# Masking one-head diagonal score banks in VectorE's maximum instruction, and writing the batch loop of attention out

## The chip, the cores and the metric

The kernel runs on 1 core of a Trainium2 chip. The metric is device microseconds of one launch, the median of several runs; lower is better. The engines are TensorE (PE in the rows, its weight loads PEld), VectorE (DVE), ScalarE (ACT), GpSimd (POOL) and SyncE (SP, which only issues transfers here).

## The reference

A small transformer of four blocks on x of shape (4, 1024, 128): layer norm and causal attention with 16 heads of width 8, layer norm and a mixture of 8 experts, layer norm and full attention, layer norm and the same experts again, each added to x. What the change touches is the first attention:

```python
att = jnp.einsum('bhtd,bhsd->bhts', q, k) * scale
causal = jnp.tril(jnp.ones((T, T), dtype=bool))
att = jnp.where(causal, att, jnp.finfo(att.dtype).min)
att = jax.nn.softmax(att, axis=-1)
y = jnp.einsum('bhts,bhsd->bhtd', att, v)
```

## The kernel before

The stages follow each other, each a block of its own: `project` (pa), `attend` (aa, causal), `feed_forward` (fa), `project` (pb), `attend` (ab, not causal), `feed_forward` (fb). `attend` runs from 88 to 605 us (aa) and from 819 to 1565 us (ab) of the profiled execution.

`attend` works on a quad at a time: 4 heads of one batch, so 4 quads a batch and 16 in all. Scores are needed twice. First, with queries on the partitions, to find each query's maximum: TensorE writes them into one of three PSUM banks of `psA`, and VectorE takes the maximum of the bank (kind "max" of a step). Later, with keys on the partitions ("scores", four banks of `psB`), where the maximum is already part of the product; ScalarE takes the exponential, GpSimd zeroes what lies above the diagonal (`affine_select`), and "weigh" multiplies by the values into `psO`. The heads e = 0 and e = 1 use the lower and the upper 64 rows of TensorE.

The maxima of a quad are 40 units in the causal attention and 64 in the other (`max_units`). A unit is one bank: a tile of 128 queries against up to 512 keys, `n` of them; where n is at most 256 two heads share the bank (`pairs` = 2). In the causal attention the unit that holds the diagonal has `diagonal` set. Of the 40 units 24 are diagonal: 8 with two heads (n = 128 or 256) and 16 with one head (n = 384 or 512). Before the scores of a diagonal unit, two matmuls write the mask into the bank (line 1187, tiles `mask_bf` and `halves`), one over 128 columns for the lower and one over 64 columns for the upper half of the queries, and the scores (line 1193) are added to it. VectorE's `tensor_reduce` (line 1125) then reads the bank, and the maximum of the two halves of the keys, negated, is taken at the end of the quad (`neg_max`, line 1131).

Each engine walks the same written list of steps (`quad_steps`), which takes the maxima of the quads ahead (up to two) in between the scores and weighings of the present one. TensorE is in order: it waits for a free `psA` bank (`a_free`), for exponentials (`exp_done`), for GpSimd's masks (`masked`). `rounds` makes 17 rounds of these lists: one that starts, 12 for the first three batches, in a hardware loop of 3 iterations with 4 rounds each (line 930), and 4 for the last batch, in straight code. The fourth round of each iteration also projects the batch (`turn_batch`, `project`).

```python
quad(first, 0, 0)
with engine.Fori(0, BATCH - 1) as b:
    for r in range(1, QUADS + 1):
        quad(middle, b, r)
for r in range(1, QUADS + 1):
    quad(end, BATCH - 1, r)
```

Of the kernel before, what the change touches and what calls it, by code (L numbers as in the profile page):

```python
# [10 lines left out]
ALU = mybir.AluOpType  # L11
ACT = mybir.ActivationFunctionType
AX = mybir.AxisListType

P = 128
BATCH, T, C = 4, 1024, 128
# [4 lines left out]
CHUNK = 512  # L21
# [15 lines left out]
KB = T // P  # L37
HT = T // HEADS
VW = D + 1
NEG = -1.0e30  # L40
# [807 lines left out]
def attend(nc, outer, name, causal, X, next_norm, V, Q, K, qk_parts, stored, late_stores, loaded, w_out, bias_out,  # L848
           ident, ident_bf, halves, mask, x_dram, max_dram):

# [9 lines left out]
    with ExitStack() as ctx:  # L860
# [11 lines left out]
        maxima = sb("maxima", [P, 2, QUAD * KB, 2], F32)  # L872
# [18 lines left out]
        a_free = sem("a_free")  # L891
# [35 lines left out]
        def rounds(engine, quad):  # L927

            quad(first, 0, 0)
            with engine.Fori(0, BATCH - 1) as b:  # L930
                for r in range(1, QUADS + 1):
                    quad(middle, b, r)
            for r in range(1, QUADS + 1):
                quad(end, BATCH - 1, r)
# [169 lines left out]
        def _(dve):  # L1104
# [4 lines left out]
            def quad(rnd, b, r):  # L1109
# [3 lines left out]
                for step in rnd.plans[r]:  # L1113
# [7 lines left out]
                    if kind == "max":  # L1121
                        s = (r + step[1]) % 2
                        e, x, pairs, qt, half, n, _ = units[step[2]]
                        j = PAIRS * e + x
                        dve.tensor_reduce(  # L1125
                            maxima[:, s].rearrange("p (j t) h -> p j t h", t=KB)[:, j:j + pairs, qt, half:half + 1],
                            bank[:, 0:pairs * n].rearrange("p (x n) -> p x n", n=n), AX.X, ALU.max
                        ).then_inc(a_free, 1)
                        if step[2] == len(units) - 1:
# [31 lines left out]
        def _(pe):  # L1161
# [3 lines left out]
            def quad(rnd, b, r):  # L1165
                use = unit = diag = 0
                turned = {}
                for step in rnd.plans[r]:
# [7 lines left out]
                    if kind == "max":  # L1176
# [4 lines left out]
                        e, x, pairs, qt, half, n, diagonal = units[k]  # L1181
                        if diagonal:

                            rows = slice(HALF_ROWS * e, HALF_ROWS * (e + 1))
                            to = bank[:, 0:pairs * n].rearrange("p (x n) -> p x n", n=n)
                            for low, columns in ((True, P), (False, HALF_ROWS)):
                                pe.matmul(to[:, :, n - columns:n],  # L1187
                                          halves[rows, HALF_ROWS:HALF_ROWS + P] if low else halves[rows, 0:P],
                                          mask[rows, 0 if low else 1, P - columns:P].unsqueeze(1)
                                          .broadcast_to([HALF_ROWS, pairs, columns]),  # L1190
                                          start=low, stop=False, skip_group_check=True)
                        for xx in range(pairs):
                            mm = pe.matmul(bank[:, xx * n:(xx + 1) * n], span(Q[q], 0, e, x + xx, P * qt, P),  # L1193
                                           span(K[q], 0, e, x + xx, CHUNK * half, n),
                                           start=not diagonal and xx == 0, stop=xx == pairs - 1,
                                           skip_group_check=True)
# [78 lines left out]
def layer(nc, x, w_qkv, w_proj, wq_t, bq, wk_t, bk, wv_t, bv, wo_t, bo, rot_cos, rot_sin, router_t, w1, w2,  # L1275
# [7 lines left out]
    with ExitStack() as ctx:  # L1283
        def sb(n, shape, dt=F32):
            return ctx.enter_context(nc.sbuf_tensor(n, shape, dt))
# [9 lines left out]
        mask = sb("mask", [P, 2, P])  # L1295
        mask_bf = sb("mask_bf", [P, 2, P], BF16)
        wqkv = sb("wqkv", [P, 3 * C])
        turned = sb("turned_w", [P, 2, HEADS, D])
# [33 lines left out]
        def load_x(first, last):  # L1332
# [15 lines left out]
                      (wb[:, 3, :], wo_t), (bv_sb[:, :], bv), (bo_sb[:, :], bo)] + [  # L1348

                      (mask[HALF_ROWS * e:HALF_ROWS * (e + 1), n, :], causal_mask[HALF_ROWS * n:HALF_ROWS * (n + 1), :])  # L1350
                      for e in range(2) for n in range(2)] + [
# [24 lines left out]
        def prepare_rest(dve):  # L1376
            dve.wait_ge(*arrived[4])
            dve.tensor_copy(ident_bf[:, :], ident[:, :]).then_inc(prepared, 1)
            dve.tensor_copy(mask_bf[:, :, :], mask[:, :, :]).then_inc(prepared, 1)
            dve.memset(halves[:, :], 0.0).then_inc(prepared, 1)  # L1380


            dve.tensor_tensor(squares[:, :], cols[:, 2:4], cols[:, 2:4], ALU.mult).then_inc(prepared, 1)
            dve.wait_ge(prepared, 9)
            for e in range(2):
                rows = slice(HALF_ROWS * e, HALF_ROWS * (e + 1))
                dve.tensor_copy(halves[rows, HALF_ROWS:P], ident[rows, rows]).then_inc(prepared, 1)
            dve.tensor_tensor(gains[:, 0:1], squares[:, 0:1], squares[:, 1:2], ALU.add).then_inc(prepared, 1)
            dve.wait_ge(prepared, 12)
            dve.tensor_tensor(gains[:, 1:2], gains[:, 0:1], cols[:, 0:1], ALU.mult).then_inc(prepared, 1)  # L1390
# [18 lines left out]
        def first_loads(qk, loaded, causal):  # L1409
            def early(sp, n):  # L1410
# [13 lines left out]
        attend(nc, ctx, "aa", True, X, norms["fa"], V, Q, K, qk_a, stored_a, late_a, loaded_a, wproj[:, :], None,  # L1424
               ident[:, :], ident_bf[:, :], halves, mask_bf, None, max_dram)
        feed_forward(nc, ctx, "fa", X, norms["fa"], norms["pb"], experts, ident[:, :], None)
# [4 lines left out]
        attend(nc, ctx, "ab", False, X, norms["fb"], V, Q, K, qk_b, stored_b, late_b, loaded_b, wb[:, 3, :],  # L1431
               bo_sb[:, :], ident[:, :], ident_bf[:, :], halves, mask_bf, x_dram, max_dram)

# [70 lines left out]
```

## Time and profile before

| | |
|---|---|
| median of 3 runs (lowest to highest) | 1706.08 us (1703.55 to 1707.14) |
| the profiled execution's own time | 1707.62 us |
| its span, first to last instruction | 1705.9 us |
| busy: TensorE, VectorE, ScalarE, GpSimd | 1561.9, 1373.4, 1139.8, 308.7 us |
| mean granted clock of TensorE (1 is full speed) | 0.943 |

The time beside the span is 1.7 us. A busy TensorE is not TensorE at its peak: matmuls are pipelined, and the recorded 0.38 us of a matmul with 512 columns overlaps those of its neighbours. VectorE's instructions overlap too, a little: the next one can start before the recorded end of the last.

### The profile page before, as it was taken

What the parts mean: (1) busy time and instruction counts of PE and PEld (TensorE: products, weight loads), DVE (VectorE), ACT (ScalarE), POOL (GpSimd) and SP (SyncE); (2) the same over time, 40 slices, a digit from 0 to 9 for tenths busy, and PEclk for the clock granted to TensorE, in tenths of its full rate; (3) what the DMA queues carried; (4) which work ended last, traced back from release to release, by engine and by line L of the source; (5) the groups of instructions that cost most, each with busy time, mean ns of one, the idle gap of its engine ahead of it and who ended that gap; (6) DMA issues with size and microseconds to landing.
All of it is one profiled execution on the core that took longest, in us unless ns stands there. A gap on an engine that the chain in (4) does not pass through costs nothing. (4 is left out here: it accounts for less than half of the span.)

```text
span 1705.9 us, 41979 instructions
## 1 busy us (share of the span) xinstructions
PE 1561.9 (92%) x12160; PEld 683.6 (40%) x12160; DVE 1373.4 (81%) x3197; ACT 1139.8 (67%) x2360; POOL 308.7 (18%) x785
## 2 busy tenths in 40 slices
PE   5589998998999989984799999899989999998998
PEld 3334443443444357752123333233323333323766
DVE  6698887886888358884899999899989999942787
ACT  4417765765767767763058787688768877886776
POOL 5613333332332411133002000000000000000110
PEclk9859999998999999987579999999999999999999
DMA  5420111111111000017901111111110111000000
GB/s 151 142 67 31 40 51 33 52 39 34 55 35 32 3 1 1 0 28 120 171 14 30 31 31 31 33 30 31 31 32 24 33 33 23 12 2 1 13 19 19
DMA packets 100933, 66.36 MB, mean 39 GB/s; under 512 B 62728, under 2 KB 85512, under 8 KB 100704
## 3 DMA queue, kind: packets, MB, share of 16 engines
q1 hardware_dynamic: 100704, 63.60, 15.6%
q8 instruction: 108, 1.77, 0.4%
q14 instruction: 121, 0.99, 0.2%
HBM read 46.00 MB, written 17.56 MB: 37 GB/s over the span
## 5 line engine op out<-in xcount | busy, mean ns | idle before, releaser
L1125 DVE TENSOR_REDUCE ab_maxima<-ab_psA 128x1 f32<-128x512 f32 x1024 | 632.4, 682 | 19.3 <-PE ab_psA L1193 17.1
L1097 ACT ACTIVATE ab_weights<-ab_psB 128x512 f32<-128x512 f32 x1024 | 527.7, 604 | 143.8 <-PE ab_psB L1238 143.7
L1097 ACT ACTIVATE aa_weights<-aa_psB 128x512 f32<-128x512 f32 (+3 forms) x768 | 314.8, 501 | 149.7 <-PE aa_psB L1238 149.6
L1125 DVE TENSOR_REDUCE aa_maxima<-aa_psA 128x1 f32<-128x512 f32 (+3 forms) x640 | 366.1, 630 | 50.5 <-PE aa_psA L1193 49.4
L1193 PE MATMUL ab_psA<-K,Q 64*128 64x512 bf16 x1024 | 271.3, 405 | 23.2 <-DVE ab_maxima L1106 20.5
L1261 PE MATMUL ab_psO<-ab_weights,ab_values 128*9 128x512 f32 x2048 | 270.2, 600 | 9.1 <-issue 8.7
L1238 PE MATMUL ab_psB<-Q,K 64*128 64x512 bf16 x2048 | 275.6, 380 | 0.5
L1193 PEld LDWEIGHTS ab_psA<-K,Q 64*128 64x128 bf16 x1024 | 77.4, 94 | 311.3 <-DVE ab_maxima L1125 258.6
L1043 POOL TENSOR_SCALAR_AFFINE_SELECT aa_weights<-aa_weights 128x128 f32<-128x128 f32 x512 | 141.1, 292 | 303.0 <-ACT aa_weights L1097 293.7
L1193 PE MATMUL aa_psA<-K,Q 64*128 64x512 bf16 (+3 forms) x768 | 192.3, 347 | 0.8 <-DVE aa_maxima L1125 0.4
L1238 PE MATMUL aa_psB<-Q,K 64*128 64x512 bf16 (+3 forms) x1536 | 190.4, 329 | 1.5 <-ACT aa_weights L1097 0.2
L1261 PE MATMUL aa_psO<-aa_weights,aa_values 128*9 128x512 f32 (+3 forms) x1536 | 161.0, 491 | 27.5 <-POOL aa_weights L1043 18.1
L1238 PEld LDWEIGHTS ab_psB<-Q,K 64*128 64x128 bf16 x2048 | 122.0, 94 | 85.0 <-ACT ab_weights L1097 21.8
L1238 PEld LDWEIGHTS aa_psB<-Q,K 64*128 64x128 bf16 x1536 | 88.7, 95 | 60.3 <-ACT aa_weights L1097 33.4
L1187 PE MATMUL aa_psA<-mask_bf,halves 64*128 64x128 bf16 (+2 forms) x768 | 95.9, 228 | 16.8 <-DVE aa_maxima L1106 14.3
L1193 PEld LDWEIGHTS aa_psA<-K,Q 64*128 64x128 bf16 x768 | 64.9, 99 | 64.6 <-DVE aa_maxima L1125 50.1
L1020 POOL CAST ab_max_parts<-ab_neg_max 128x32 bf16<-128x32 f32 x16 | 3.4, 209 | 480.6 <-DVE ab_neg_max L1131 480.6
L672 DVE SCALAR_TENSOR_TENSOR X<-fb_psY,fb_weight,X 128x128 f32 (+1 forms) x256 | 72.0, 344 | 22.7 <-PE fb_psY L706 21.4
L672 DVE SCALAR_TENSOR_TENSOR X<-fa_psY,fa_weight,X 128x128 f32 (+1 forms) x256 | 72.1, 344 | 20.1 <-PE fa_psY L706 18.8
L1187 PEld LDWEIGHTS aa_psA<-mask_bf,halves 64*128 64x128 bf16 x768 | 50.8, 96 | 78.6 <-DVE aa_maxima L1125 47.4
L706 PEld LDWEIGHTS fb_psY<-w_sb,fb_hidden 128*128 128x128 f32 x512 | 65.8, 191 | 37.6 <-DVE X L672 15.3
L706 PEld LDWEIGHTS fa_psY<-w_sb,fa_hidden 128*128 128x128 f32 x512 | 65.6, 191 | 37.9 <-DVE X L672 16.1
(150 smaller groups left out, 1447.8 us busy)
## 6 DMA issues: line engine op xcount, KB each, us to landing
Q<-q_parts_b SPq DMA_DIRECT2D x288, 32.0 KB
K<-k_parts_b SPq DMA_DIRECT2D x288, 32.0 KB
Q<-q_parts_a SPq DMA_DIRECT2D x64, 96.0 KB
K<-k_parts_a SPq DMA_DIRECT2D x64, 96.0 KB
q_parts_a<-qk_split SPq DMA_DIRECT2D x24, 128.0 KB, 2.5
k_parts_a<-qk_split SPq DMA_DIRECT2D x24, 128.0 KB, 2.4
q_parts_b<-qk_split SPq DMA_DIRECT2D x24, 128.0 KB, 2.9
k_parts_b<-qk_split SPq DMA_DIRECT2D x24, 128.0 KB, 3.1
```

Source lines behind the costliest of these rows:

```text
L672: dve.scalar_tensor_tensor(x, psY[:, e % YS, flat(u)], weight[:, k % 2, u, e:e + 1], x, ALU.mult, ALU.add).then_inc(added, 1)
L706: mm = pe.matmul(psY[:, n % YS, flat(u)], hidden[:, n % HS, flat(u)], W["w2"][:, n % E, :], start=True, stop=True)
L1020: pool.tensor_copy(max_parts[:, s, 0, :], neg_max[:, s, :]).then_inc(max_step, 1)
L1043: pool.affine_select(out=w, in_=w, pattern=[[1, P]], compare_op=ALU.is_ge, fill=0.0, base=0, channel_multiplier=-1).then_inc(masked, 1)
L1097: act.activation(weights[:, weight_slot(unit), 0:n], psB[:, unit % SCORE_SLOTS, 0:n], ACT.Exp, scale=SCALE).then_inc(exp_done, 1)
L1125: dve.tensor_reduce(maxima[:, s].rearrange("p (j t) h -> p j t h", t=KB)[:, j:j + pairs, qt, half:half + 1], bank[:, 0:pairs * n].rearrang ...
L1187: pe.matmul(to[:, :, n - columns:n], halves[rows, HALF_ROWS:HALF_ROWS + P] if low else halves[rows, 0:P], mask[rows, 0 if low else 1, P - ...
L1193: mm = pe.matmul(bank[:, xx * n:(xx + 1) * n], span(Q[q], 0, e, x + xx, P * qt, P), span(K[q], 0, e, x + xx, CHUNK * half, n), start=not d ...
L1238: mm = pe.matmul(psB[:, (unit + e) % SCORE_SLOTS, 0:CHUNK - n0], span(K[q], n, e, x, P * kb, P), span(Q[q], n, e, x, CHUNK * h + n0, CHUNK ...
L1261: mm = pe.matmul(psO[32 * j:32 * j + VW, n0:CHUNK], values[:, (r - back) % 2, QUAD * kb + j if causal else KB * j + kb, :], weights[:, wei ...
```

## The change

A diagonal unit with one head no longer gets its mask from TensorE. VectorE takes its maximum with `tensor_tensor_reduce`, which adds a row of the mask (`mask_row`, n columns that are zero but for the last 128) to the bank, writes the sum back into the bank, and takes the maximum of the sum. Diagonal units with two heads keep the two mask matmuls. `mask_row` is loaded and cleared once at the start. And in `rounds` the hardware loop over batches becomes a Python loop, so that its instructions stand three times in the program, for both attentions and on every engine.

```diff
-            with engine.Fori(0, BATCH - 1) as b:
+            for b in range(BATCH - 1):
                 for r in range(1, QUADS + 1):
                     quad(middle, b, r)
...
-                        e, x, pairs, qt, half, n, _ = units[step[2]]
+                        e, x, pairs, qt, half, n, diagonal = units[step[2]]
                         j = PAIRS * e + x
-                        dve.tensor_reduce(
-                            maxima[:, s].rearrange("p (j t) h -> p j t h", t=KB)[:, j:j + pairs, qt, half:half + 1],
-                            bank[:, 0:pairs * n].rearrange("p (x n) -> p x n", n=n), AX.X, ALU.max
-                        ).then_inc(a_free, 1)
+                        if diagonal and pairs == 1:
+
+                            dve.tensor_tensor_reduce(
+                                bank[:, 0:n], bank[:, 0:n], mask_row[:, CHUNK - n:CHUNK],
+                                1.0, NEG, ALU.add, ALU.max, maxima[:, s, j * KB + qt, half:half + 1]
+                            ).then_inc(a_free, 1)
+                        else:
+                            dve.tensor_reduce(
...
-                        if diagonal:
+                        if diagonal and pairs > 1:
...
-                                           start=not diagonal and xx == 0, stop=xx == pairs - 1,
+                                           start=xx == 0 and not (diagonal and pairs > 1), stop=xx == pairs - 1,
...
+                      (mask_row[:, CHUNK - P:CHUNK], causal_mask)] + [
...
+            dve.memset(mask_row[:, 0:CHUNK - P], 0.0).then_inc(prepared, 1)
```

On VectorE the first units of the causal attention stand so before (`aa_psA` is the bank, 128x1 or 128x2 the maxima of one or two heads):

```order
L1105 MEMSET aa_psO 128x512
L1106 MEMSET aa_maxima 128x128
L1125 TENSOR_REDUCE aa_maxima<-aa_psA 128x2 x4
L1125 TENSOR_REDUCE aa_maxima<-aa_psA 128x1 x12
L1125 TENSOR_REDUCE aa_maxima<-aa_psA 128x2 x2
```

and now, where ISA is the name of both halves of the new instruction:

```order
L1105 MEMSET aa_psO 128x512
L1106 MEMSET aa_maxima 128x128
L1132 TENSOR_REDUCE aa_maxima<-aa_psA 128x2 x4
L1127 ISA aa_psA,aa_maxima<-aa_psA,mask_row 128x384
L1127 ISA aa_maxima 128x1
L1127 ISA aa_psA,aa_maxima<-aa_psA,mask_row 128x384
L1127 ISA aa_maxima 128x1
```

Each one-head diagonal unit has become two instructions: one over the bank, and a second one that writes only the one maximum per partition. The increment of `a_free`, which gives the bank back to TensorE, stands on the second.

On TensorE the first round, just behind the transpose of the maxima, stood so before (`aa_psA<-K,Q` are scores for maxima, `aa_psB<-Q,K` the scores proper, `aa_psO` the weighing):

```order
L1238 MATMUL aa_psB<-Q,K 128x512 x8
L1187 MATMUL aa_psA<-mask_bf,halves 128x128
L1187 MATMUL aa_psA<-mask_bf,halves 128x64
L1193 MATMUL aa_psA<-K,Q 128x384
L1187 MATMUL aa_psA<-mask_bf,halves 128x128
L1187 MATMUL aa_psA<-mask_bf,halves 128x64
L1193 MATMUL aa_psA<-K,Q 128x384
L1187 MATMUL aa_psA<-mask_bf,halves 128x128
L1187 MATMUL aa_psA<-mask_bf,halves 128x64
L1193 MATMUL aa_psA<-K,Q 128x384
L1261 MATMUL aa_psO<-aa_weights,aa_values 9x128 x4
```

and now:

```order
L1246 MATMUL aa_psB<-Q,K 128x512 x8
L1201 MATMUL aa_psA<-K,Q 128x384 x3
L1269 MATMUL aa_psO<-aa_weights,aa_values 9x128 x4
L1201 MATMUL aa_psA<-K,Q 128x512 x2
L1246 MATMUL aa_psB<-Q,K 128x512 x8
```

The order of the units is the same; the six mask matmuls are gone.

Where the loop of the causal attention began, TensorE had before:

```order
L1193 MATMUL aa_psA<-K,Q 128x512 x2
L930 UNCONDITIONAL_BRANCH
L930 ISA
L1261 MATMUL aa_psO<-aa_weights,aa_values 9x512 x4
L1173 ISA
L1187 MATMUL aa_psA<-mask_bf,halves 128x256
```

and now:

```order
L1201 MATMUL aa_psA<-K,Q 128x512 x2
L1269 MATMUL aa_psO<-aa_weights,aa_values 9x512 x4
L1195 MATMUL aa_psA<-mask_bf,halves 128x256
L1195 MATMUL aa_psA<-mask_bf,halves 128x2x64
L1201 MATMUL aa_psA<-K,Q 128x128 x2
```

The branch into the loop, the branch back at its end and the instructions that work out semaphore values from the loop's register are gone, on this engine as on the others.

## Rows read from the trace of the kernel before

**Rows 1.** Stretches of one plain round, of aa and ab: us, busy us by engine

```profile
321.40:350.20 28.80, 27.42 (x301) 12.39 (x297) 24.21 (x47) 20.41 (x52) 9.98 (x37) 1.00 0.15 45
1121.20:1162.80 41.60, 41.60 (x333) 14.39 (x329) 40.79 (x71) 33.87 (x67) 1.33 (x5) 1.00 0.13 31
```

**Rows 2.** VectorE in time order, six of aa's `neg_max`: start us, us

```profile
168.51 0.22 DVE L1131 TENSOR_REDUCE aa_neg_max<-aa_maxima 128x32 f32<-128x64 f32 x1
...
292.58 0.22 DVE L1131 TENSOR_REDUCE aa_neg_max<-aa_maxima 128x32 f32<-128x64 f32 x1
...
350.20 0.22 DVE L1131 TENSOR_REDUCE aa_neg_max<-aa_maxima 128x32 f32<-128x64 f32 x1
...
382.34 0.22 DVE L1131 TENSOR_REDUCE aa_neg_max<-aa_maxima 128x32 f32<-128x64 f32 x1
...
419.04 0.22 DVE L1131 TENSOR_REDUCE aa_neg_max<-aa_maxima 128x32 f32<-128x64 f32 x1
...
538.54 0.22 DVE L1131 TENSOR_REDUCE aa_neg_max<-aa_maxima 128x32 f32<-128x64 f32 x1
```

**Rows 3.** The same of ab

```profile
943.02 0.22 DVE L1131 TENSOR_REDUCE ab_neg_max<-ab_maxima 128x32 f32<-128x64 f32 x1
...
1121.21 0.22 DVE L1131 TENSOR_REDUCE ab_neg_max<-ab_maxima 128x32 f32<-128x64 f32 x1
...
1204.37 0.22 DVE L1131 TENSOR_REDUCE ab_neg_max<-ab_maxima 128x32 f32<-128x64 f32 x1
...
1250.64 0.22 DVE L1131 TENSOR_REDUCE ab_neg_max<-ab_maxima 128x32 f32<-128x64 f32 x1
...
1298.97 0.22 DVE L1131 TENSOR_REDUCE ab_neg_max<-ab_maxima 128x32 f32<-128x64 f32 x1
...
1470.60 0.22 DVE L1131 TENSOR_REDUCE ab_neg_max<-ab_maxima 128x32 f32<-128x64 f32 x1
```

**Rows 4.** TensorE in time order where ab's loop first turns back

```profile
1082.26 0.47 PE L1193 MATMUL ab_psA<-K,Q 64*128 64x512 bf16 x2
1087.14 1.90 PE L1261 MATMUL ab_psO<-ab_weights,ab_values 128*9 128x512 f32 x8 [4.41 <-issue]
```

**Rows 5.** TensorE's sequencer at the loop's line: ns minimum/median/maximum

```profile
L930 PEldq COMPARE_BRANCH  x6: 79/3807/4545, 268.5 to 1438.5; - x6
```

**Rows 6.** The stretch behind that turn; the third number from the end is the clock

```profile
1087.10:1092.40 5.30, 5.26 (x24) 1.00 (x28) 1.94 (x4) 1.93 (x4) 0.00 (x0) 0.50 0.29 84
```

**Rows 7.** TensorE in time order, masks of three units with 384 keys

```profile
326.04 0.24 PE L1187 MATMUL aa_psA<-mask_bf,halves 64*128 64x128 bf16 x2
...
326.13 0.26 PE L1187 MATMUL aa_psA<-mask_bf,halves 64*128 64x128 bf16 x2
...
326.59 0.26 PE L1187 MATMUL aa_psA<-mask_bf,halves 64*128 64x128 bf16 x2
```

**Rows 8.** VectorE in time order: neighbours of four kinds

```profile
28.09 0.68 DVE L410 TENSOR_TENSOR pa_full<-pa_psJ,cos 128x512 f32<-128x512 f32 x1
28.69 0.68 DVE L410 TENSOR_TENSOR pa_turned<-pa_psJ,sin 128x512 f32<-128x512 f32 x1
...
52.64 0.38 DVE L112 BATCH_NORM_AGGREGATE mv<-stats 128x2 f32<-128x6 f32 x4
...
87.76 0.48 DVE L1105 MEMSET aa_psO<- 128x512 f32 x1 [0.48 <-PEq L226]
...
1081.59 2.48 DVE L1125 TENSOR_REDUCE ab_maxima<-ab_psA 128x1 f32<-128x512 f32 x4
```

**Rows 9.** VectorE in time order, in the round of rows 1 (aa)

```profile
325.38 4.99 DVE L1125 TENSOR_REDUCE aa_maxima<-aa_psA 128x2 f32<-128x512 f32 x9 [0.27 <-PE aa_psA L1193]
330.53 3.29 DVE L1125 TENSOR_REDUCE aa_maxima<-aa_psA 128x1 f32<-128x512 f32 x6 [0.17 <-PE aa_psA L1193]
...
341.48 4.99 DVE L1125 TENSOR_REDUCE aa_maxima<-aa_psA 128x1 f32<-128x512 f32 x9 [0.23 <-PE aa_psA L1193]
...
349.47 0.69 DVE L1125 TENSOR_REDUCE aa_maxima<-aa_psA 128x1 f32<-128x512 f32 x1 [0.31 <-PE aa_psA L1193]
```

More of the change, by code:

```diff
@@ L848, in attend @@
 def attend(nc, outer, name, causal, X, next_norm, V, Q, K, qk_parts, stored, late_stores, loaded, w_out, bias_out,
-           ident, ident_bf, halves, mask, x_dram, max_dram):
+           ident, ident_bf, halves, mask, mask_row, x_dram, max_dram):
     with ExitStack() as ctx:
@@ L1122, in quad @@
                         s = (r + step[1]) % 2
-                        e, x, pairs, qt, half, n, _ = units[step[2]]
+                        e, x, pairs, qt, half, n, diagonal = units[step[2]]
                         j = PAIRS * e + x
-                        dve.tensor_reduce(
-                            maxima[:, s].rearrange("p (j t) h -> p j t h", t=KB)[:, j:j + pairs, qt, half:half + 1],
-                            bank[:, 0:pairs * n].rearrange("p (x n) -> p x n", n=n), AX.X, ALU.max
-                        ).then_inc(a_free, 1)
+                        if diagonal and pairs == 1:
[5 more added lines that the diff above has]
+                            dve.tensor_reduce(
+                                maxima[:, s].rearrange("p (j t) h -> p j t h", t=KB)[
+                                    :, j:j + pairs, qt, half:half + 1],
+                                bank[:, 0:pairs * n].rearrange("p (x n) -> p x n", n=n), AX.X, ALU.max
+                            ).then_inc(a_free, 1)
                         if step[2] == len(units) - 1:
@@ L1296, in layer @@
         mask_bf = sb("mask_bf", [P, 2, P], BF16)
+        mask_row = sb("mask_row", [P, CHUNK])
         wqkv = sb("wqkv", [P, 3 * C])
@@ L1380, in prepare_rest @@
             dve.memset(halves[:, :], 0.0).then_inc(prepared, 1)
+            dve.memset(mask_row[:, 0:CHUNK - P], 0.0).then_inc(prepared, 1)
             dve.tensor_tensor(squares[:, :], cols[:, 2:4], cols[:, 2:4], ALU.mult).then_inc(prepared, 1)
-            dve.wait_ge(prepared, 9)
+            dve.wait_ge(prepared, 10)
             for e in range(2):
@@ L1388, in prepare_rest @@
             dve.tensor_tensor(gains[:, 0:1], squares[:, 0:1], squares[:, 1:2], ALU.add).then_inc(prepared, 1)
-            dve.wait_ge(prepared, 12)
+            dve.wait_ge(prepared, 13)
             dve.tensor_tensor(gains[:, 1:2], gains[:, 0:1], cols[:, 0:1], ALU.mult).then_inc(prepared, 1)
@@ L1424, in layer @@
         attend(nc, ctx, "aa", True, X, norms["fa"], V, Q, K, qk_a, stored_a, late_a, loaded_a, wproj[:, :], None,
-               ident[:, :], ident_bf[:, :], halves, mask_bf, None, max_dram)
+               ident[:, :], ident_bf[:, :], halves, mask_bf, mask_row, None, max_dram)
         feed_forward(nc, ctx, "fa", X, norms["fa"], norms["pb"], experts, ident[:, :], None)
@@ L1431, in layer @@
         attend(nc, ctx, "ab", False, X, norms["fb"], V, Q, K, qk_b, stored_b, late_b, loaded_b, wb[:, 3, :],
-               bo_sb[:, :], ident[:, :], ident_bf[:, :], halves, mask_bf, x_dram, max_dram)
+               bo_sb[:, :], ident[:, :], ident_bf[:, :], halves, mask_bf, mask_row, x_dram, max_dram)
         def store(sp, i, k, signal):
```

## Prediction

> **What bounds the kernel now.** I read the busy time by stretch first, for one plain round of each attention. In the non-causal one (ab) a round takes 41.60 us, TensorE is covered by recorded matmuls all through and VectorE works 40.79 us of it: both are full, and the change touches none of their work there. In the causal one (aa) a round takes 28.80 us, TensorE shows 27.42 us and VectorE 24.21 us [rows 1]. VectorE has 4.6 us to spare in a round of aa, but not everywhere: in time order it works through nine units without a pause from 325.38 to 330.37 and again from 341.48 to 346.47 [rows 9], and there TensorE waits for a bank, as at 326.59, where a mask stands 0.46 us behind the one before it [rows 7]. So aa is a chain in which the two engines take turns, with TensorE the tighter one.
>
> Then I laid the starts of `neg_max`, one a round, side by side. From the same point of one loop iteration to the next aa takes 124.07, 126.46 and 119.50 us [rows 2], and ab 178.19, 177.76 and 171.63 us [rows 3]. The work is the same; the first two contain the loop's turn back, the third leaves the loop. What an iteration needs without a loop follows from its rounds: three plain ones and one that projects. In aa that is 3 x 28.80 [rows 1] + 32.14 (350.20 to 382.34) [rows 2] = 118.54 us; in ab 3 x 41.60 [rows 1] + 46.27 (1204.37 to 1250.64) [rows 3] = 171.07 us. So the four turns back cost 5.53, 7.92, 7.12 and 6.69 us, 27.3 us together, and leaving the loop costs 0.96 and 0.56 us, 1.5 us together.
>
> TensorE in time order shows what such a turn is. Behind the matmuls of 1082.26 nothing runs until 1087.14, and the 4.41 us are put down to issue, not to another engine [rows 4]; its sequencer's branch at the loop's line takes a median of 3.8 us over its six executions, and 79 ns in the quickest [rows 5]. For the 5.3 us behind, the granted clock is 0.50, the lower of its two levels (1.2 GHz), and eight weighing matmuls take 1.90 us [rows 4, 6]. Idle time and slow stretch together make the 7 us.
>
> **The change part by part.**
>
> *The loop written out.* No branch is taken, so the idle time goes, and with it the low clock, which in this stretch follows the idle time. I take the 27.3 us whole. Of leaving the loop, which may be the loop's or the last batch's own, I take half, 0.75 us; its ends are 0 and 1.5. Sum: -28.0 us. The rounds themselves should not become shorter through the register work that is gone, since rows of rounds in the loop are what the 118.54 is made of; I book nothing there.
>
> *Mask matmuls gone.* Sixteen units a quad lose two matmuls each. At 326.04 and 326.13 the masks of two units of different halves of TensorE start 0.09 us apart [rows 7], so a unit's masks hold the engine for up to 0.09 us, 1.4 us a round. But this is worth something only where TensorE isn't waiting for a bank.
>
> *VectorE's new instruction.* It is two: one over the bank, and one that writes the maximum, and the bank is given back by the second. Neither is in the trace. The first reads a bank and an SBUF row, as the rotary products do, of which neighbours start 0.60 us apart for 512 elements [rows 8]. The reduction it replaces has four in 2.48 us; with 0.69 us for one alone [rows 9] that is (2.48 - 0.69)/3 = 0.60 us apart [rows 8]. So the first costs nothing extra by its nearest row. What is new is that it writes 512 elements into the bank, too. A memset of a bank takes 0.48 us [rows 8]: below, writing beside reading, 0; above, writing after it, 0.48 us for 512 elements and some 0.42 us for the mean of 384 and 512. I take 0, since the products of line 410 also write as many as they read. For the second instruction the nearest row is the smallest on VectorE, four aggregations in 0.38 us [rows 8]: 0.095 us each at most, and less, since that holds the last one's way to its end; I take 0.07 us as its price if it follows like any other. It could be as little as 0, if it hides in the 0.08 us by which neighbours overlap. If it must wait until the first has ended it costs more: a `neg_max`, which waits for the reduction before it, starts 0.73 us behind it (349.47 to 350.20) [rows 2, 9] in place of 0.60, so the price is 0.07 + 0.12 = 0.19 us. I take 0.07, nearest to its own kind of row, with 0 and 0.19 as the ends. Call the price of both together d.
>
> The Trainium skill, "VectorE: DVE Perf Modes", section "The DRAIN you can't avoid", says that the next operation does not start until the pipe is empty, which speaks for the upper end; by it the sum below would come out at no change. The trace doesn't bear it out where nothing is waited for: four reductions of 0.69 us fit in 2.48 us [rows 8].
>
> *What d does to a round of aa.* I walk through the three places. (1) From 325.38 nine units follow each other, eight of them one-head diagonals: 8d = 0.56 us later. Back to back the next unit could start at 330.29, 0.08 us before the recorded end as its neighbours do, and it starts at 330.53 [rows 9]; so 0.24 us are absorbed, and 0.32 us reach TensorE through the bank that comes free late. The masks saved here buy nothing, since TensorE waits for banks. (2) From 341.48 four of the nine are such units: 0.28 us later. Behind it VectorE next waits for TensorE's transposes, but in between TensorE waits for two of these banks, and I let 0.20 us reach it. (3) The last four, of 512 keys, stand among scores, where TensorE doesn't wait for banks; they alternate between its halves, so two masks in one place and one in another come off its path, 3 x 0.08 = 0.24 us. As a formula: (8d - 0.24) + (4d - 0.08) - 0.24 = 12d - 0.56 us a round; 0.28 us for d = 0.07. Fifteen quads are handled in such rounds: +4.2 us. With d = 0 it is -8.4 us, with d = 0.04 and 0.10, a half off either way, -1.2 and +9.6 us.
>
> The sixteenth quad's maxima are taken at the start, with nothing else to do: +16d = 1.1 us, or nothing if TensorE is ahead there too.
>
> *Set-up.* One memset of 384 elements on VectorE, three quarters of the 0.48 us of 512, +0.4 us, as VectorE's preparation ends the project stage; 0 if another engine ends it. One more load of 64 KB lies among the last inputs and hides behind the projection; uncovered it would cost a few tenths.
>
> *Sum* against the profiled execution's 1707.6 us: -28.0 + 4.2 + 1.1 + 0.4 = -22.3, so 1685.3 us; that execution lies 1.5 us over the median of the runs shown, so the median should be **1684 us**.
>
> **The rivals.**
>
> *TensorE gains its masks.* If the places where TensorE waits for a bank dissolve when it runs ahead, all 0.09 us of 16 units in 15 rounds are a gain, 21.6 us, and nothing is paid for d: 1706.1 - 28.0 + 1.1 + 0.4 - 21.6 = 1658 us; half of it 1669 us. For it: TensorE is covered for 27.42 of 28.80 us and VectorE has 4.6 us to spare [rows 1]. Against it: twelve of the sixteen units stand in the two places where VectorE doesn't pause [rows 9].
>
> *The second instruction waits for the first.* d = 0.19: 12d - 0.56 = 1.7 us in 15 rounds, 25.8 us, and 3.0 us at the start: 1706.1 - 28.0 + 25.8 + 3.0 + 0.4 = 1707 us, no change. For it: the value it writes is ready only when the first is through. Against it: it reads no memory, and no semaphore stands between the two.
>
> *The bank is read and written at half the pace.* d = 0.42 + 0.07 = 0.49, and VectorE becomes the bound of aa: 24.2 + 16 x 0.49 = 32.0 us a round, some 34 us with the waits at turns from one kind of step to another that stay, 5.2 us over 28.8. In 15 rounds 78 us, and 7.8 us at the start: 1706.1 - 28.0 + 78 + 7.8 + 0.4 = 1764 us, slower. It decides from d = 0.18 up, where 196d - 8.4 + 0.4 reaches the 28.0 us of the loop. For it: no row shows VectorE reading and writing one bank. Against it: reading a bank and writing elsewhere costs no more than reading alone [rows 8].
>
> *Straight code stalls as the loop did*, so the loop's part isn't won: 1706.1 + 5.7 = 1712 us. Against it: the first and the last rounds are straight code of the same kind, and leaving the loop cost 1.5 us, not 7. The Trainium skill, "Runtime: NRT & Kernel Launch", section "Instruction fetch mechanics", says that fetching ahead is sequential and that a taken branch stalls it; the branch of 3.8 us agrees [rows 5].
>
> **How the numbers follow.** The forecast has 60 in 100, with a range of its own from 1677 (d = 0.04 and all of leaving the loop won) to 1690 us (d = 0.10 and none of it). TensorE's gain has 15, the waiting second instruction 14, the half pace 7, stalling straight code 4. The range from 1662 to 1704 us leaves out the far end of TensorE's gain (5), half pace and stalling code (11) and a part of the waiting second instruction. Within 0.2% (3.4 us, about what a measurement of this kernel tells from no change) lies most of the waiting second instruction, 9; slower are half pace and stalling code, 11; faster 80.
>
> **What would show it.** Right: no gap put down to issue at four places in aa and ab, clock 1.00 through both; ab's rounds unchanged at 41.6 us; in aa plain rounds of 29.0 to 29.2 us; two rows per one-head diagonal on VectorE, the second 0.06 to 0.09 us behind the end of what the first occupies. A second instruction that starts 0.18 us later than that, or a first that lasts over 0.8 us, makes the prediction wrong to the slow side; plain aa rounds under 28.5 us make it wrong to the fast side.

## The result and the profile after

The changed kernel takes 1683.42 us (median of 4 runs, 1678.15 to 1685.34) against 1706.61 us (1703.55 to 1707.76) of the kernel before on the same chip, a ratio of 0.9869 with an interval of 0.9849 to 0.9888. The profiled execution of after took 1685.34 us with a span of 1683.5 us.

The two plain rounds that answer to [rows 1], in stretches of after; the columns are again the stretch, its length, the busy us (and instructions) of TensorE, its weight loads, VectorE, ScalarE and GpSimd, the granted clock, and DMA:

```profile
289.85:318.89 29.04, 27.01 (x269) 10.57 (x265) 24.68 (x62) 20.50 (x52) 10.03 (x37) 1.00 0.14 43
1105.63:1147.23 41.60, 41.60 (x333) 13.36 (x329) 40.75 (x70) 33.85 (x67) 1.33 (x5) 1.00 0.14 31
```

The round of ab is the same to the digit. The round of aa is 0.24 us *longer* than the 28.80 us of before, with 0.41 us less of TensorE and 0.47 us more of VectorE.

VectorE in time order, `neg_max` of aa and of ab at the same point of each batch, as in [rows 2, 3]:

```profile
169.90 0.22 DVE L1139 TENSOR_REDUCE aa_neg_max<-aa_maxima 128x32 f32<-128x64 f32 x1
...
289.85 0.22 DVE L1139 TENSOR_REDUCE aa_neg_max<-aa_maxima 128x32 f32<-128x64 f32 x1
...
409.52 0.22 DVE L1139 TENSOR_REDUCE aa_neg_max<-aa_maxima 128x32 f32<-128x64 f32 x1
...
529.18 0.22 DVE L1139 TENSOR_REDUCE aa_neg_max<-aa_maxima 128x32 f32<-128x64 f32 x1
...
934.21 0.22 DVE L1139 TENSOR_REDUCE ab_neg_max<-ab_maxima 128x32 f32<-128x64 f32 x1
...
1105.63 0.22 DVE L1139 TENSOR_REDUCE ab_neg_max<-ab_maxima 128x32 f32<-128x64 f32 x1
...
1276.96 0.22 DVE L1139 TENSOR_REDUCE ab_neg_max<-ab_maxima 128x32 f32<-128x64 f32 x1
...
1448.27 0.22 DVE L1139 TENSOR_REDUCE ab_neg_max<-ab_maxima 128x32 f32<-128x64 f32 x1
```

A batch now takes 119.95, 119.67 and 119.66 us in aa (124.07, 126.46 and 119.50 before) and 171.42, 171.33 and 171.31 us in ab (178.19, 177.76, 171.63): all alike, 10.8 and 13.5 us less. That is the place of the gain. TensorE in time order at the point of [rows 4], and the stretch behind it, as in [rows 6]:

```profile
1073.24 0.47 PE L1201 MATMUL ab_psA<-K,Q 64*128 64x512 bf16 x2
1073.64 1.05 PE L1269 MATMUL ab_psO<-ab_weights,ab_values 128*9 128x512 f32 x8
```

```profile
1073.60:1078.90 5.30, 4.87 (x42) 1.60 (x40) 4.82 (x9) 4.40 (x10) 0.42 (x1) 1.00 0.33 77
```

The eight weighing matmuls follow at once where 4.41 us of issue stood, they take 1.05 instead of 1.90 us, and the clock is 1.00 instead of 0.50. The branch of [rows 5] isn't in the program any more.

Of the new VectorE instructions there are 256 pairs. First the rows of their line (ns minimum/median/maximum), then units of 512 keys in time order: three that follow each other, at the place of the first row of [rows 9], and the first two of the last query tile:

```profile
L1127 DVE CUSTOM_DVE_ANT_0 aa_psA<-aa_psA,mask_row x256: 555/644/735, 89.8 to 558.0; 128x384 f32<-128x384 f32 x64, 128x512 f32<-128x512 f32 x64
L1127 DVE DVE_READ_ACCUMULATOR2_ANT aa_maxima<- x256: 136/141/145, 90.3 to 558.6; 128x1 f32 x128
```

```profile
325.60 0.73 DVE L1127 CUSTOM_DVE_ANT_0 aa_psA<-aa_psA,mask_row 128x512 f32<-128x512 f32 x1
326.25 0.14 DVE L1127 DVE_READ_ACCUMULATOR2_ANT aa_maxima<- 128x1 f32 x1
326.25 0.73 DVE L1127 CUSTOM_DVE_ANT_0 aa_psA<-aa_psA,mask_row 128x512 f32<-128x512 f32 x1
326.90 0.14 DVE L1127 DVE_READ_ACCUMULATOR2_ANT aa_maxima<- 128x1 f32 x1
326.90 0.73 DVE L1127 CUSTOM_DVE_ANT_0 aa_psA<-aa_psA,mask_row 128x512 f32<-128x512 f32 x1
...
345.17 0.69 DVE L1127 CUSTOM_DVE_ANT_0 aa_psA<-aa_psA,mask_row 128x512 f32<-128x512 f32 x1
345.77 0.14 DVE L1127 DVE_READ_ACCUMULATOR2_ANT aa_maxima<- 128x1 f32 x1
345.77 0.73 DVE L1127 CUSTOM_DVE_ANT_0 aa_psA<-aa_psA,mask_row 128x512 f32<-128x512 f32 x1
```

Units start 0.65 us apart, where the reductions of [rows 8] start 0.60 us apart: both instructions together cost 0.05 us more than the reduction. The recorded 0.14 us of the second lie beside the next unit's first. The unit of 345.17 tells the two instructions apart: no reading-out stands ahead of it, it is recorded with 0.69 us like a reduction alone [rows 9], and the next unit starts 0.60 us behind it. So reading and writing one bank costs nothing; the 0.05 us comes where such a unit stands directly behind the reading-out of another one.

The stages by their starts and ends in the two traces: the rounds of aa between the second and the last `neg_max` 429.0 to 418.4 us, those of ab between the first and the last 653.4 to 640.0; aa up to its first `neg_max` 23.1 to 23.8, its first round 27.6 to 29.6, its end behind the last `neg_max` 39.6 to 40.1 (TensorE's last work of aa ends at 607.7 us in the trace of before, not at 605); attention starts at 86.9 instead of 88.5 us. The rest is equal within 0.2. Sum: -10.6 - 13.4 + 0.7 + 2.0 + 0.5 - 1.6 = -22.4 us, the difference of the spans.

Two things didn't fit and had to be tested: why a plain round of aa got longer (VectorE's price, or something else), and why aa's first round did.

### The profile page after: what moved, and what is told of

It reads as the page before. It is cut to its first block and busy times, and to the rows that moved or that the text cites. A ratio compares the mean times of both kernels' runs of the same rounds, so it can differ in the third digit from the quotient of the medians.

```text
span 1683.5 us, 34319 instructions
## 1 busy us (share of the span) xinstructions
PE 1548.0 (92%) x11648; PEld 640.8 (38%) x11648; DVE 1381.1 (82%) x3454; ACT 1139.9 (68%) x2360; POOL 308.6 (18%) x785
## 5 line engine op out<-in xcount | busy, mean ns | idle before, releaser
L1132 DVE TENSOR_REDUCE aa_maxima<-aa_psA 128x1 f32<-128x512 f32 (+2 forms) x384 | 226.5, 640 | 34.0 <-PE aa_psA L1201 33.3
L1127 DVE CUSTOM_DVE_ANT_0 aa_psA<-aa_psA,mask_row 128x384 f32<-128x384 f32 (+1 forms) x256 | 151.5, 655 | 0.6 <-PE aa_psA L1201 0.5
L1246 PEld LDWEIGHTS ab_psB<-Q,K 64*128 64x128 bf16 x2048 | 112.2, 94 | 95.8 <-ACT ab_weights L1097 22.1
L1246 PEld LDWEIGHTS aa_psB<-Q,K 64*128 64x128 bf16 x1536 | 80.9, 94 | 67.2 <-ACT aa_weights L1097 35.2
L134 POOL TENSOR_TENSOR xn<-X,mv 128x512 f32<-128x512 f32 x32 | 36.8, 1150 | 230.4 <-DVE mv L112 230.2
```

What stands on the lines that cost most here:

```text
L134: pool.tensor_tensor(xn[:, p, :].rearrange("p (u c) -> p u c", c=C), x, mv[:, p, :, 0].unsqueeze(2).broadcast_to([P, CT, C]), ALU.subtract ...
L1127: dve.tensor_tensor_reduce(bank[:, 0:n], bank[:, 0:n], mask_row[:, CHUNK - n:CHUNK], 1.0, NEG, ALU.add, ALU.max, maxima[:, s, j * KB + qt, ...
L1132: dve.tensor_reduce(maxima[:, s].rearrange("p (j t) h -> p j t h", t=KB)[:, j:j + pairs, qt, half:half + 1], bank[:, 0:pairs * n].rearrang ...
L1246: mm = pe.matmul(psB[:, (unit + e) % SCORE_SLOTS, 0:CHUNK - n0], span(K[q], n, e, x, P * kb, P), span(Q[q], n, e, x, CHUNK * h + n0, CHUNK ...
```

## The experiments

**Straight loops alone.** The kernel before with the loop of `rounds` written out, all masks on TensorE.

```diff
-            with engine.Fori(0, BATCH - 1) as b:
+            for b in range(BATCH - 1):
```

> The loops written out, and every mask left with TensorE. My theory: the loops are all of the gain and the masks a loss of 4 to 6 us (0.8 us at the start, 1.7 us in the first round through a later clock, some 0.2 us in the other rounds), so 25 to 28 us under the kernel before, ratio 0.984 to 0.986, plain rounds of aa at 28.8 us and the first round at 27.6 us. Rival, TensorE gains by the masks it no longer does: this version is slower than the changed kernel, ratio over 0.987, plain rounds over 29.05 us.

Measured: 1680.99 us, ratio 0.9862 (0.9841 to 0.9882), not to be told from the whole change. Its rounds between the second and the last `neg_max` of aa take 419.3 us, those of ab 639.6. And a plain round of aa, with no mask on VectorE:

```profile
287.44:316.50 29.06, 27.49 (x301) 12.32 (x297) 24.21 (x47) 20.43 (x52) 10.03 (x37) 1.00 0.15 43
```

It is 29.06 us long, as in the changed kernel, and not 28.8 as the theory had it. So the loop is the whole gain, and the 0.25 us by which a plain round got longer come with straight code, not with VectorE's masks. aa's end takes 40.1 us here, too; why that is 0.5 us more than before stays open.

**ab's loop kept.** The changed kernel, with the hardware loop in the attention that has no mask.

```diff
-            for b in range(BATCH - 1):
-                for r in range(1, QUADS + 1):
-                    quad(middle, b, r)
+            if causal:
+                for b in range(BATCH - 1):
+                    for r in range(1, QUADS + 1):
+                        quad(middle, b, r)
+            else:
+                with engine.Fori(0, BATCH - 1) as b:
+                    for r in range(1, QUADS + 1):
+                        quad(middle, b, r)
```

> The changed kernel with the hardware loop back in the second attention alone. My theory: a taken turn costs what it did before, so two stalls of 4.4 us come back there with the low clock behind them, and ab is 12.5 to 14 us longer than in the changed kernel; ratio to the kernel before 0.993 to 0.996. Rival, the loop's register work or the straight code's length matters in every round: plain rounds of ab differ from 41.6 us, or ab differs by less than 10 us.

Measured: 1692.77 us, 0.9931 (0.9912 to 0.9949), and 650.6 us for ab's rounds instead of 640.0. Here are TensorE at ab's first turn, its sequencer's branch, and the stretch behind, with the columns of [rows 4 to 6]:

```profile
1070.84 0.47 PE L1206 MATMUL ab_psA<-K,Q 64*128 64x512 bf16 x2
1074.77 1.05 PE L1274 MATMUL ab_psO<-ab_weights,ab_values 128*9 128x512 f32 x8 [3.46 <-issue]
```

```profile
L935 PEldq COMPARE_BRANCH  x3: 76/3529/3796, 1071.0 to 1424.5; - x3
```

```profile
1074.70:1079.80 5.10, 5.03 (x30) 1.02 (x32) 2.58 (x4) 2.06 (x4) 0.00 (x0) 0.67 0.31 75
```

The gap and the low clock are back. The two rounds that turn back take 46.64 and 48.03 us where the changed kernel has 42.19 and 42.08; plain rounds stay at 41.6. So the loop costs ab 10.6 us here, less than the 12.5 to 14 expected and than the 13.4 of the kernel before, where the gap is 4.41 us. What a turn costs isn't one figure: aa's two rounds that turn back in the kernel before take 34.24 and 36.70 us.

**The starting round's masks on TensorE again**, and **useless masks beside VectorE's.** Both look at aa's first round. In the first the units of the starting round go back to TensorE's masks; in the second TensorE writes masks into the banks of that round which the scores then overwrite, so that its stream of matmuls is that of before and the rest that of after.

```diff
-                        if diagonal and pairs == 1:
+                        if diagonal and pairs == 1 and (rnd is not first):
```

> The changed kernel, but all maxima taken in the starting round keep TensorE's masks. My theory: the starting stretch is 0.8 us shorter and the first round 1.7 to 2.0 us (the clock rises 6 us earlier), 2.5 to 2.8 us under the changed kernel; later rounds as in it. Rival, the first round is longer because VectorE is slower there and not because of the clock: the granted clock rises when it did in the changed kernel, and only VectorE's 1 to 1.5 us come back.

```diff
-                        if diagonal and pairs > 1:
+                        if diagonal and (pairs > 1 or rnd is first):
```

> The changed kernel, with TensorE writing the masks of the starting round as well; the scores then overwrite them, so they are work without use and VectorE does just what it does in the changed kernel. If the clock is what lengthens the first round, it rises some 6 us earlier and the first round is 1.7 us shorter, though TensorE has more to do. If VectorE is, nothing becomes shorter.

Measured: 1679.05 us, 0.9842 (0.9823 to 0.9862), and 1680.40 us, 0.9849 (0.9826 to 0.9872). aa up to its first `neg_max` takes 23.1 us with TensorE's masks and 23.8 with VectorE's. The first round behind it takes 27.6 us in the first of the two, but 29.67 in the second, with the masks back, and 27.68 in the version with ab's loop, without them. So it doesn't hang on TensorE's masks, and the theory that TensorE's clock rises late because they are missing falls. One round of the first and one of the second is 1 us longer than its like (30.58 and 30.60 instead of 29.54 us), and so is one of a later version, with ScalarE's waits exchanged (30.98 instead of 29.48); I have no cause for it.

**The changed kernel once more**, without an edit.

> The changed kernel once more, for one profile. If the first round of aa (29.63 us in its profile, 27.56 before) is long because of something in this program, it is 29.6 again; if it falls out by chance from one execution to the next, as the versions with and without VectorE's masks there suggest (27.7 and 29.7 in two that both have them), it lies somewhere between 27 and 30. Plain rounds of aa 29.05, of ab 41.6, as in the profile that is known.

Measured: 1679.57 us, and a first round of 27.69 us. The same 6 us of the time line, in the first profile and in this one (the first `neg_max` stands at 110.73 and 111.55 us):

```profile
122.00:128.00 6.00, 5.61 (x31) 1.37 (x29) 3.78 (x6) 3.95 (x9) 2.34 (x8) 0.50 0.01 3
```

```profile
122.00:128.00 6.00, 5.45 (x47) 1.92 (x47) 4.25 (x7) 4.98 (x10) 2.34 (x8) 0.80 0.00 0
```

The clock had risen to its upper level for part of this stretch in the one execution and not at all in the other, of one and the same program. The 2.0 us are of that execution, not of the change. Plain rounds are 29.05 and 41.6 us in both.

**The order of two waits.** With that, the 0.25 us of a round are left. TensorE's product of weights and values on a diagonal block waits for two semaphores, first in the code for ScalarE's exponentials (`exp_done`), then, on line 1253, for GpSimd's masks (`masked`), which come last. In the loop a register instruction works out the value of the second wait, and in the trace it carries the first one; the late wait is left to the matmul. In straight code there is no such instruction, the matmul carries the wait written first, and the late one stands in a semaphore instruction of its own. The rows of line 1253 (ns minimum/median/maximum) in the kernel before, and then with straight loops alone:

```profile
L1253 PEldq ALU_OP  x84: 32/32/32, 154.4 to 509.6; - x84
L1253 PEldq EVENT_SEMAPHORE  x40: 51/51/51, 127.1 to 594.5; - x40
```

```profile
L1253 PEldq EVENT_SEMAPHORE  x112: 51/51/51, 125.5 to 583.6; - x112
```

GpSimd's last masks of the quad and TensorE's product that waits for them, in the kernel before (a plain round in the loop) and in straight loops alone:

```profile
294.16 1.51 POOL L1043 TENSOR_SCALAR_AFFINE_SELECT aa_weights<-aa_weights 128x128 f32<-128x128 f32 x6
...
295.24 0.62 PE L1261 MATMUL aa_psO<-aa_weights,aa_values 128*9 128x256 f32 x8 [1.24 <-POOL aa_weights L1043]
```

```profile
289.02 1.51 POOL L1043 TENSOR_SCALAR_AFFINE_SELECT aa_weights<-aa_weights 128x128 f32<-128x128 f32 x6
...
290.19 0.62 PE L1261 MATMUL aa_psO<-aa_weights,aa_values 128*9 128x256 f32 x8 [1.33 <-POOL aa_weights L1043]
```

TensorE starts 1.08 us behind the start of the six masks in the loop, and 1.17 us in straight code. So the theory: the wait that ends last stands in an instruction of its own, and what follows it starts later. ScalarE's exponentials have such a pair, too (`c_done` written first, `b_ready` last). Three versions exchange the two lines, so that the late wait is carried by the instruction itself. The first has it on ScalarE alone and builds on the version whose starting round is masked by TensorE:

```diff
-                    if x == 0:
-                        act.wait_ge(c_done, b * (QUADS * G) + (r * G + unit // QUAD + 1))
-                    for _ in range(2):
+                    for i in range(2):
                         act.wait_ge(b_ready, b * (QUADS * U) + (r * U + unit + 1))
+                        if x == 0 and i == 0:
+                            act.wait_ge(c_done, b * (QUADS * G) + (r * G + unit // QUAD + 1))
```

> This is the version with the starting round's masks on TensorE (1679.05 us), and in it ScalarE's two waits ahead of the first exponential of each four change places: the semaphore of the score bank, which comes last, is waited for by the exponential itself, and the one for the free weights buffers by a semaphore instruction of its own ahead of it. Theory (the 0.25 us by which a plain round of aa is longer in straight code, with or without VectorE's masks, comes from that order: without a register instruction between the two, the late wait had become an instruction of its own and the exponential starts later behind it): plain rounds of aa 28.8 instead of 29.05, the fourteen rounds 419.3 to about 416, the time about 1676. Rival (straight code itself, by the reading of its instructions, or TensorE's waits): plain rounds stay at 29.05 and the time at 1679. Rounds of ab stay at 41.6 by both. All is computed as in the kernel before.

Measured: 1675.49 us, 0.9826 (0.9804 to 0.9849); plain rounds 28.98 us instead of 29.04. So ScalarE's wait is a quarter of it, and this theory's 28.8 is missed. The second has TensorE's pair exchanged as well:

```diff
-                        pe.wait_ge(exp_done, b * (QUADS * U) + ((r - back) * U + QUAD * (g + 1) + SCORE_SLOTS))
                         if causal and kb >= 4 * h:
                             diag += QUAD
                             pe.wait_ge(masked, b * (QUADS * DIAG) + (r * DIAG + diag))
+                        pe.wait_ge(exp_done, b * (QUADS * U) + ((r - back) * U + QUAD * (g + 1) + SCORE_SLOTS))
```

> As the version before it, and besides TensorE's two waits ahead of a product of weights with values on a diagonal block change places: the wait for GpSimd's mask, which comes last, is carried by the matmul, the one for the exponentials by a semaphore instruction ahead of it. Theory: TensorE's stall for GpSimd at the round's end (1.24 us in the loop, 1.34 in straight code) falls by up to 0.1, plain rounds 28.7 to 28.8, the time 1674.5 to 1676. Rival (the order matters on ScalarE alone, or on neither): as the version before it, 28.8 or 29.05. All is computed as in the kernel before.

Measured: 1673.16 us, 0.9814 (0.9791 to 0.9836); plain rounds 28.80. The third is the kernel before with straight loops and both pairs exchanged:

> The kernel before with straight loops, all masks on TensorE as there, and both pairs of waits in the new order. It gives the price of VectorE's masks in full rounds apart from that of straight code, by its difference to the version with both waits, whose masks are VectorE's in all rounds but the starting one. Theory of the forecast: 0.28 us a round dearer by VectorE, so this one has plain rounds of 28.5 to 28.8 and is 3 to 4 us faster than the version with both waits. Rival (the masks cost nothing or give 0.06 us a round back, as the two earlier versions in straight code say): plain rounds within 0.1 of that version's, the time within 1.5 us. All is computed as in the kernel before.

Measured: 1676.88 us, 0.9819 (0.9794 to 0.9844); plain rounds 28.81. A plain round of the version with VectorE's masks, then of the one with TensorE's, and in the latter the pair of rows shown above:

```profile
284.99:313.79 28.80, 26.96 (x269) 10.53 (x265) 24.68 (x63) 20.52 (x51) 10.03 (x37) 1.00 0.14 44
```

```profile
285.81:314.62 28.81, 27.42 (x301) 12.28 (x297) 24.21 (x46) 20.41 (x52) 10.03 (x37) 1.00 0.15 44
```

```profile
287.39 1.51 POOL L1043 TENSOR_SCALAR_AFFINE_SELECT aa_weights<-aa_weights 128x128 f32<-128x128 f32 x6
...
288.47 0.62 PE L1261 MATMUL aa_psO<-aa_weights,aa_values 128*9 128x256 f32 x8 [1.24 <-POOL aa_weights L1043]
```

The 1.08 us and the loop's 28.81 us are back in straight code. That shows the order of the waits as the cause of the 0.25 us: straight code as such, or the reading of its instructions, costs a plain round nothing that shows here. And the two rows of the rounds show the net price of VectorE's masks in a round: none (-0.01 us). The theory that this version would be 3 to 4 us faster than the second is missed. The fourteen rounds from aa's second `neg_max` to its last take 415.3 us with them and 415.7 without. The times differ by 3.7 us; of the spans' 5.6 us, 4.3 lie in the two stages between the attentions, which are the same code in both, and 0.7 in the clock of the first round. What TensorE saves on masks it waits for VectorE at once. In the changed kernel, at both halves of a plain round:

```profile
295.21 0.33 PE L1201 MATMUL aa_psA<-K,Q 64*128 64x384 bf16 x1 [0.20 <-DVE aa_maxima L1127]
...
311.52 0.33 PE L1201 MATMUL aa_psA<-K,Q 64*128 64x384 bf16 x1 [0.20 <-DVE aa_maxima L1127]
```

**VectorE's masks at the last tile alone.** First in the changed kernel, then in the version with both pairs of waits exchanged and TensorE's masks in the starting round.

```diff
-                        if diagonal and pairs == 1:
+                        if diagonal and pairs == 1 and (qt == KB - 1):
```

> The changed kernel with VectorE's masks in the four units of the last query tile alone (place 3 of the forecast), TensorE's masks in the other one-head units; waits as in the changed kernel. Forecast: at this place the end of VectorE's work on the round's maxima is what TensorE's next turn waits for, and the masks taken off TensorE there give 0.24 us a round, 29.06 to 28.8, time about 1677 beside the 1680.99 of straight loops alone; prologue 23.3 (four units of the sixteen). Rival (nothing waits there): plain rounds 29.05, time 1681. All is computed as in the kernel before.

> The version with both pairs of waits in the new order (1673.16 us), with VectorE's masks in the four units of the last query tile alone, and none in the starting round; the other one-head units are masked by TensorE again. Theory (taking the masks off TensorE gains only at the last tile, 0.19 us a round in the version that did that alone, and the other eight units cost about as much; this adds to the waits' 0.25): plain rounds 28.6 instead of 28.80, the fourteen rounds 415.3 to about 412.6, the time about 1670.5. Rival (once the waits are in the new order, GpSimd's mask or ScalarE sets the round and the last tile gives nothing more): plain rounds 28.8, 1673. All is computed as in the kernel before.

Measured: 1678.43 us, 0.9841 (0.9818 to 0.9864), and 1675.82 us, 0.9839 (0.9821 to 0.9856). A plain round of each:

```profile
287.65:316.53 28.88, 27.24 (x293) 11.91 (x289) 24.34 (x51) 20.43 (x52) 10.06 (x37) 1.00 0.15 44
```

```profile
284.73:313.37 28.64, 27.17 (x293) 11.86 (x289) 24.33 (x50) 20.42 (x51) 10.10 (x37) 1.00 0.15 44
```

0.18 us less than with no masks on VectorE (29.06), and 0.16 less than with masks in all its one-head units (28.80). So the last tile is where taking masks off TensorE pays, and the other twelve units give it back. Over fourteen rounds that is 1.8 us (415.3 to 413.5), which the times of whole runs don't show: 1673.16 and 1675.82 us have intervals that overlap. Of the versions tried, the one with VectorE's masks in all rounds but the starting one and both pairs of waits exchanged has the lowest time, 0.9814 of the kernel before.

The masks on VectorE with both loops kept were not tried.

## Why the prediction came out, step by step

1684 us was forecast and 1683.42 measured, inside the forecast's own range of 1677 to 1690. Of its steps one missed outright, a second was sized too high and hid it, and that the two numbers lie so close is luck.

*Turning back.* Right in place and mechanism, a little too high in size. A batch in straight code, without the waits' new cost, takes 118.97 us in aa (285.81 to 404.78) and 171.30 in ab (1100.50 to 1271.80), in the version with straight loops and exchanged waits. So the four turns cost 5.1, 7.5, 6.9 and 6.5 us, 25.9 by the unrounded figures and not 27.3: I had made a batch out of three plain rounds, and its first round is longer in straight code as well (29.31 against 28.81 us, and 42.1 against 41.6). Leaving the loop gave 0.9 us, booked at 0.75, though 0.4 of it is the waits' (next step): in the changed kernel the batch that leaves takes 119.66 us in aa, 119.50 before. Together 26.8 us against the forecast's 28.0. That straight code might stall as the loop did is excluded: TensorE's four idle stretches put down to issue, 3.52, 3.82, 4.41 and 4.27 us in the kernel before, are all gone, and no other one over 0.5 us has come in either attention. The Trainium skill, "Runtime: NRT & Kernel Launch", section "Instruction fetch mechanics", has the branch break the fetching ahead; the traces agree, with the gap of 3.46 us where a loop stays and none where it goes.

*The rounds through the work on registers that is gone: booked at nothing.* This step missed. The rounds of aa got 0.25 us longer, since the register instructions had carried the early waits, and the late ones now stand in instructions of their own: 419.3 - 415.7 = 3.6 us over fourteen rounds, and with the ends of the two attentions (40.1 to 39.1 and 52.0 to 51.4) 5.2 us that the exchange of two pairs of lines gives back. In ab's rounds nothing shows; there VectorE is full. Part of the 5.2 us isn't new: the last batch was straight code before, too. Its two rounds at aa's end take 29.68 and 29.53 us in the kernel before, as with straight loops alone (29.63 and 29.53), against 29.31 and 29.26 with the waits exchanged, and ab's end takes 52.0 us in it already. So the rows of before held a sign of this step: of the 0.96 us that the prediction read as leaving the loop in aa, 0.37 were these waits.

*The masks on TensorE.* Right in kind: they buy nothing where it waits for a bank, and it waits for VectorE there, 0.20 us twice a round. The gain at the last tile, 0.24 us in the forecast, is 0.16 to 0.18.

*VectorE's price d.* The first instruction costs nothing extra, as taken (0.60 us from start to start in the unit of 345.17). Both together cost 0.05 behind another such unit, 0.07 forecast, between the ends of 0 and 0.19. The second starts 0.08 us before the recorded end of the first, so the rival at 1707 us falls, and units 0.60 to 0.65 us apart rule out the one at half the pace. The sign asked for, the second row 0.06 to 0.09 us behind what the first occupies, wasn't met to the letter: it stands 0 to 0.05 behind those 0.60 us. The Trainium skill, "VectorE: DVE Perf Modes", section "Two Vector instructions with no wait between them", says that an operation that also writes out its accumulator is two instructions, and the trace agrees, 256 of each; the rule of the section "The DRAIN you can't avoid" that spoke for the upper end isn't what these rows show, since the next unit starts 0.65 us behind one that is recorded with 0.73. The same section names an exception that fits them: an operation that isn't held starts earlier.

*What d does to a round.* 12d - 0.56 is +0.04 us with d = 0.05, and -0.01 was measured in the exchanged versions and -0.06 in the unexchanged ones (419.3 to 418.4 over fourteen). So the formula's sum comes out with the measured price, but its parts do so less well: with 0.05 it has +0.28 us for the twelve units of the first two places and -0.24 for the last one, where 0.16 to 0.18 each way were measured, and the two errors cancel. Most of the +4.2 us booked were 0.07 instead of 0.05, twelve times in fifteen rounds. TensorE's gain of its masks, the rival at 1658 to 1669 us, isn't there.

*The start.* 16d was booked as 1.1 us and is 0.7 (23.1 to 23.8), about 16 x 0.05. The memset of `mask_row` was booked at 0.4 us and cost nothing. VectorE's rows in the changed kernel, then with straight loops alone:

```profile
83.09 0.38 DVE L1391 MEMSET mask_row<- 128x384 f32 x1
83.38 0.60 DVE L1394 TENSOR_TENSOR squares<-cols 128x2 f32<-128x2 f32 x1
...
86.21 0.48 DVE L1105 MEMSET aa_psO<- 128x512 f32 x1 [0.47 <-PEq L226]
```

```profile
82.99 1.00 DVE L1383 TENSOR_TENSOR squares<-cols 128x2 f32<-128x2 f32 x1
...
86.22 0.48 DVE L1105 MEMSET aa_psO<- 128x512 f32 x1 [0.47 <-PEq L226]
```

`squares` ends at 83.98 or 83.99 with the memset or without it: the 0.38 us lie in time that was recorded there already. What it waited for the rows don't show.

*What would show it.* "Plain aa rounds of 29.0 to 29.2 us" was met with 29.04, and proves how little a number that agrees is worth: it was meant to show VectorE's price, and the version without that price has 29.06. Only undoing one part at a time told the 3.6 us of the waits from the 4.2 us of VectorE that weren't there. In the sum the errors cancel, which no step of the prediction foresaw: -26.8 for the loop, +3.6 for the waits, -0.9 for VectorE's masks in rounds, +0.7 at the start, against -28.0, 0, +4.2, +1.1 and +0.4. The 1.0 us by which the span's -22.4 is less is the first round's 2.0, the start's -1.6 and the end's 0.5, but for rounding. In the second profiled execution, with a first round of 27.69 us, the same program took 1679.57 us and not 1685.34, so an agreement to 1 us isn't evidence for the steps.

## What to carry to other kernels

A taken branch costs the idle time that a trace puts down to issue and also the slow stretch of TensorE behind it; read both from starts of the same point in each iteration, and subtract rounds of their own kind, a batch's first one too. When a loop is written out, look at every instruction with two waits: write the one that ends last first, so that the instruction itself carries it and not a semaphore instruction ahead of it. Work taken off the busier engine is worth something only at the place where it isn't waiting for the other one; a version that moves a part of it finds the place.

## What the runs showed of the hardware

- VectorE adds a row to a PSUM bank, writes the sum back into it and takes its maximum at the pace of the maximum alone (0.60 us from start to start for 512 keys). Reading the result out delays the next such unit by 0.05 us, though it is recorded with 0.14 us.
- Where the loop turns back, TensorE stood idle for 3.46 to 4.41 us in each of the six turns recorded (four in the kernel before, two where ab's loop was kept); in straight code it didn't at any.
- A late wait in an instruction of its own makes a dependent TensorE start 0.09 us later (1.17 against 1.08 us), and a round of aa 0.25 us longer with ScalarE's beside it.
- TensorE's granted clock at the start of an attention can rise later in one execution than in the next of the same program (0.50 and 0.80 in the same stretch), and the first round was 1.9 us longer for it (29.63 and 27.69 us). The two profiled executions of the changed kernel lie 5.8 us apart (1685.34 and 1679.57 us): 1.9 of it in that round, 4.5 in the stages behind the two attentions (212.2 and 210.5 us, 141.3 and 138.5 us), and 0.8 the other way in the start of the first attention.
